# A second FFN computed channel-major from un-normalised rows, in a three-stage transformer block on eight cores

**Profiler page.** The page is one execution under the profiler, slowest core; times in us unless marked ns, Lnnn a source line. Parts: engine busy times, 40 slices in busy tenths (PEclk is TensorE's granted clock), DMA queues, the critical chain, the costliest instruction groups (busy, mean ns, idle before and its releaser), DMA issues.

```text
span 64.6 us, 1680 instructions; the slowest of 8 cores (61.5 to 64.6 us)
## 1 busy us (share of the span) xinstructions
PE 53.4 (83%) x627; PEld 32.3 (50%) x627; DVE 42.4 (66%) x185; ACT 29.7 (46%) x84; POOL 13.3 (21%) x26
## 2 busy tenths in 40 slices
PE   4997659998999675999897999879299499999750
PEld 1344233543975144876574665555265264546440
DVE  0075715499778718979980989838835689989510
ACT  0073500363225445995994769939240232154400
POOL 5212300698039425005200000000210002000000
PEclk9999985599999999999999999999999999999999
DMA  0749830000000000000000000000000000000011
GB/s 0 139 77 271 251 131 12 0 0 0 0 5 0 0 0 10 0 5 0 0 10 0 0 0 10 0 0 10 0 0 0 0 10 5 0 0 0 0 41 41
DMA packets 1880, 1.66 MB, mean 26 GB/s; under 512 B 336, under 2 KB 1616, under 8 KB 1872
## 3 DMA queue, kind: packets, MB, share of 16 engines
q1 hardware_dynamic: 1152, 0.95, 6.1%
q10 hardware_dynamic: 720, 0.60, 3.3%
HBM read 1.42 MB, written 0.13 MB: 24 GB/s over the span
## 4 chain that ended last, share of the span: by engine, by line
PE 50%; DVE 25%; DMA 11%; issue 5%; ACT 2%; POOL 2%; SPq 1%; DVEq 0%
DMA w<-in_w 11%; PE psum L916 9%; PE psum L805 7%; PE psum L902 6%; PE psum L825 5%; PE psum L810 4%; PE psum L938 4%; PE psum L945 4%; DVE a_sc L605 3%; PE psum L819 3%; PE psum L960 2%; DVE n_bnst L402 2%; DVE f_u L468 2%; DVE f_v L473 2%; DVE x L496 2%
## 5 line engine op out<-in xcount | busy, mean ns | idle before, releaser
L754 ACT ACTIVATE a_pr<-a_sc,a_mx 128x192 f32<-128x192 f32 x32 | 12.7, 447 | 3.8 <-DVE a_mx L605 3.8
L605 DVE CUSTOM_DVE_ANT_0 a_sc<-psum,bands 128x192 f32<-128x192 f32 x32 | 9.5, 353 | 4.7 <-PE psum L902 4.6
L831 PE MATMUL psum<-const-bfloat16-1.0 128*128 128x512 bf16 x33 | 10.7, 447 | 0.8 <-PEq L1097 0.8
L339 POOL TENSOR_TENSOR n_rstd<-n_ve,mhalf 128x1 f32<-128x1 f32 x6 | 3.8, 641 | 31.6 <-DVE n_ve L410 31.5
L805 PE MATMUL psum<-w,f_xnT 128*128 128x512 f32 (+1 forms) x12 | 6.8, 671 | 1.3 <-DMA w<-in_w 1.3
L916 PE MATMUL psum<-ident,a_pr 128*128 128x128 f32 x48 | 7.0, 280 | 0.1
L902 PE MATMUL psum<-k,qm 32*64 32x192 f32 x128 | 4.7, 346 | 1.7 <-DVE a_mx L605 1.0
L707 ACT ACTIVATE f_th<-f_u 128x512 f32<-128x512 f32 x5 | 3.2, 631 | 6.3 <-DVE f_u L468 6.3
L916 PEld LDWEIGHTS psum<-ident,a_pr 128*128 128x128 f32 x48 | 5.1, 140 | 1.8 <-issue 1.1
L468 DVE TENSOR_TENSOR f_u<-psum,f_sc 128x512 f32<-128x512 f32 x5 | 3.5, 692 | 3.5 <-PE psum L805 3.0
L712 ACT ACTIVATE f_hT<-psum 128x256 f32<-128x256 f32 x10 | 3.4, 383 | 5.1 <-PE psum L819 5.0
(11 more groups left out here) (76 smaller groups left out, 79.1 us busy)
## 6 DMA issues: line engine op xcount, KB each, us to landing
w<-in_w ACTq DMA_DIRECT2D x1, 259.5 KB, 7.6
w<-in_w ACTq DMA_DIRECT2D x2, 128.0 KB, 4.5
w<-in_w SPq DMA_DIRECT2D x2, 128.0 KB, 7.1
w<-in_w SPq DMA_DIRECT2D x1, 256.0 KB, 8.1
x<-in_x SPq DMA_DIRECT2D x1, 128.0 KB, 2.4
out<-x SPq DMA_DIRECT2D x2, 64.0 KB, 1.6
bands<-in_bands SPq DMA_DIRECT2D x1, 96.0 KB, 7.9
x<-in_x SPq DMA_DIRECT2D x1, 64.0 KB, 4.0
```

The lines of the kernel that those rows point to most:

```text
L339: nc.gpsimd.tensor_tensor(n.rstd[:, t, :], n.ve[:, t, :], m.mhalf[:, 0:1], ALU.pow).then_inc(n.s_rstd, 1)
L605: nc.vector.tensor_tensor_reduce(out=a.sc[:, pair, at], in0=a.score[i][:, 0:KEYS], in1=m.bands[:, head // H, :], scale=-HD ** -0.5, scalar ...
L754: nc.scalar.activation(a.pr[:, pair, e * KEYS:(e + 1) * KEYS], a.sc[:, pair, e * KEYS:(e + 1) * KEYS], ACT.Exp, bias=a.mx[:, head:head + 1 ...
L831: nc.tensor.matmul(m.idle_ps[bank][:, 0:columns], nc.const_aps.tensor(1.0, [P, P], BF16), nc.const_aps.tensor(1.0, [P, columns], BF16), st ...
```

**Old kernel.**

| what | value |
|---|---|
| timed runs | 65.06, 65.20, 65.22 us (median 65.20) |
| profiled execution, span of its slowest core (core 7) | 64.6 us |
| spans of all cores in it | 61.5 to 64.6 us |
| PE busy | 53.4 us (83%) |
| DVE busy | 42.4 us (66%) |
| ACT busy | 29.7 us (46%) |
| chain that ended last | PE 50%, DVE 25%, DMA 11%, issue 5% |
| granted PE clock, 40 slices of 1.6 us | 0.9 or more, but for slices 7 to 10: 0.8, 0.5, 0.5, 0.9 |

**Computes.**

```python
# x: (1, 2048, 128) float32; 16 heads of 8; 8 experts of 64, top 2
x = x + 0.5 * ffn(layernorm(x), gate_w, w1, w2, w3)
x = x + attention(layernorm(x), in_proj_w, in_proj_b, out_w, out_b)
x = x + 0.5 * ffn(layernorm(x), gate_w, w1, w2, w3)

def attention(x, ...):         # row i sees rows j with |i - j| <= 64
    q, k, v = split(x @ in_proj_w.T + in_proj_b)
    return softmax(where(|i - j| > 64, -inf, q k^T / sqrt(8))) v @ out_w.T + out_b

def ffn(x, gate_w, w1, w2, w3):
    scores = softmax(x @ gate_w)
    scale[t, e] = scores[t, e] if e is among the top 2 of row t else 0
    xs = scale.T[:, :, None] * x[None]
    h = silu(xs @ w1) * (xs @ w3)      # per expert
    return (h @ w2).sum(over experts)
```

**Change tried.** The second FFN is written anew for the rows' own x2. Its gate, w1 and w3 are multiplied on the chip by (I - 1/C), before attention, in the place of idle matmuls; three ACT copies bring the products to SBUF. x2 is transposed as it is and copied. The products with w1 and w3 have hidden channels on partitions and rows on columns (four 128-column matmuls each), with channels ordered so that partition p holds expert p mod 8. The scale (gate softmax, top-2 mark, 1/std) is written 16 times along 128 columns, transposed once on PE, and read from PSUM by both halves; its square likewise. The hidden layer is then h = (tanh(a s / 2) + 1) (a b s^2), already on partitions for w2, so the four transposes and their copies are gone. First FFN: same work, other order of channels. In the last quads PE's order, DVE's order and the PSUM banks change, and the idle matmuls of the end are gone.

```diff
 
     a.score = [bank[0], bank[1], bank[2], bank[3]]
     a.pT_ps = [bank[4][:, 0:3 * P], bank[5][:, 0:3 * P]]
-    a.ot_ps = bank[6][:, 0:2 * P]
+    a.ot_ps = [bank[i][:, 0:2 * P] for i in (6, 6, 6, 3)]
     a.ox = bank[7][:, 0:2 * P]
     a.oT_ps = bank[7][:, 0:P]
     a.pj = bank[7][:, 0:C]
 
-    n3.xnT_ps = [bank[i][:, 0:P] for i in (0, 2)]
-    f2.logits = [bank[i][:, 0:E] for i in (1, 3)]
-    f2.a = [bank[i] for i in (0, 2)]
-    f2.b = [bank[i] for i in (1, 5)]
-    f2.hT_ps = [[bank[i][:, 0:2 * P] for i in pair] for pair in ((0, 1), (2, 5))]
-    f2.y_ps = [bank[i][:, 0:C] for i in (0, 2)]
+    m.w1c_ps, m.w3c_ps = bank[2], bank[3]
+    m.gatec_ps = bank[6][:, 0:E]
+
+    f2.xT_ps = [bank[i][:, 0:P] for i in (0, 4)]
+    f2.logits = [bank[i][:, 0:E] for i in (1, 5)]
+    f2.a = [bank[i] for i in (2, 3)]
+    f2.b = [bank[i] for i in (6, 7)]
+    f2.scT = [bank[i][:, 0:P] for i in (0, 4)]
+    f2.sqT = [bank[i][:, 0:P] for i in (1, 5)]
+    f2.y_ps = [bank[i][:, 0:C] for i in (6, 7)]
 
...
-        nc.gpsimd.tensor_tensor(f.uu[:, t, :].rearrange("p (e f) -> p e f", e=E),
-                                f.u[:, t, :].rearrange("p (e f) -> p e f", e=E),
-                                f.sc[:, t, :].unsqueeze(2).broadcast_to([P, E, FH]), ALU.mult).then_inc(f.s_uu, 1)
+        nc.gpsimd.tensor_tensor(f.uu[:, t, :].rearrange("p (f e) -> p f e", e=E),
+                                f.u[:, t, :].rearrange("p (f e) -> p f e", e=E),
+                                f.sc[:, t, :].unsqueeze(1).broadcast_to([P, FH, E]), ALU.mult).then_inc(f.s_uu, 1)
...
     nc.gpsimd.affine_select(m.ident, m.ident, [[-1, P]], ALU.is_equal, 0.0, base=0, channel_multiplier=1
                             ).then_inc(m.ident_set, 1)
     nc.gpsimd.memset(m.mhalf[:], -0.5).then_inc(m.mhalf_set, 1)
...
         dve.wait_ge(a.s_x2, t + 1)
         stats(n3, m.x2, t)
         moments(n3, t)
-        centred(n3, m.x2, t)
         variance(n3, t)
+
+    def best(f, t):
+        largest(f, t)
+        places(f, t)
+        shift(n3, f, t)
...
+    def gate_places(f, t):
+        dve.wait_ge(f.s_topi, t + 1)
+        nc.vector.tensor_tensor(f.each[:, t], m.iota.unsqueeze(1).broadcast_to([P, 2, E]),
+                                f.topi[:, t, 0:2].unsqueeze(2).broadcast_to([P, 2, E]), ALU.is_equal
+                                ).then_inc(f.s_each, 1)
+        dve.wait_ge(f.s_each, t + 1)
+        nc.vector.tensor_tensor(f.both[:, t, :], f.each[:, t, 0, :], f.each[:, t, 1, :], ALU.add).then_inc(f.s_both, 1)
+        dve.wait_ge(f.s_both, t + 1)
+        dve.wait_ge(n3.s_rstd, t + 1)
+        nc.vector.tensor_scalar(f.hot[:, t, :], f.both[:, t, :], n3.rstd[:, t, :], None, ALU.mult).then_inc(f.s_hot, 1)
+
+    def gate_scales(f, t):
+        quotient(f, t)
+        dve.wait_ge(f.s_rsum, t + 1)
+        dve.wait_ge(f.s_hot, t + 1)
+        shape = [P, P // E, E]
+        nc.vector.scalar_tensor_tensor(f.sc[:, t, :].rearrange("p (r e) -> p r e", e=E),
+                                       f.ex[:, t, :].unsqueeze(1).broadcast_to(shape), f.rsum[:, t, :],
+                                       f.hot[:, t, :].unsqueeze(1).broadcast_to(shape), ALU.mult, ALU.mult
+                                       ).then_inc(f.s_sc, 1)
+
+    def gate_squares(f, t):
+        dve.wait_ge(f.s_sc, t + 1)
+        nc.vector.tensor_tensor(f.sq[:, t, :], f.sc[:, t, :], f.sc[:, t, :], ALU.mult).then_inc(f.s_sq, 1)
+
+    def chunks_of(ap):
+        return ap.rearrange("p (n q) -> p n q", q=P)
+
+    def for_chunks(ap):
+        return ap.unsqueeze(1).broadcast_to([P, 2, P])
+
+    def up_product(f, t):
+        dve.wait_ge(f.s_a_sb, t + 1)
+        dve.wait_ge(f.s_b, t + 1)
+        nc.vector.tensor_tensor(f.ab[:, t, :], f.b[t], f.a_sb[:, t, :], ALU.mult).then_inc(f.s_ab, 1)
+
+    def gated_half(f, t, i):
+        half = (LOWER, UPPER)[i]
+        dve.wait_ge(f.s_a_sb, t + 1)
+        dve.wait_ge(f.s_scT, t + 1)
+        nc.vector.tensor_tensor(chunks_of(f.u[:, t, half]), for_chunks(f.scT[t]), chunks_of(f.a_sb[:, t, half]),
+                                ALU.mult).then_inc(f.s_u[t], 1)
+
+    def weighted_half(f, t, i):
+        half = (LOWER, UPPER)[i]
+        dve.wait_ge(f.s_ab, t + 1)
+        dve.wait_ge(f.s_sqT, t + 1)
+        nc.vector.tensor_tensor(chunks_of(f.ww[:, t, half]), for_chunks(f.sqT[t]), chunks_of(f.ab[:, t, half]),
+                                ALU.mult).then_inc(f.s_ww[t], 1)
+
+    def turned_half(f, t, i):
+        half = (LOWER, UPPER)[i]
+        dve.wait_ge(f.s_th[t], i + 1)
+        dve.wait_ge(f.s_ww[t], i + 1)
+        nc.vector.scalar_tensor_tensor(f.hT[:, t, 2 * i:2 * i + 2, :].rearrange("p n q -> p (n q)"), f.th[:, t, half],
+                                       1.0, f.ww[:, t, half], ALU.add, ALU.mult).then_inc(f.s_h[t], 1)
...
             normalised(n2, m.x1, HALO)
+        if quad == 6:
+            outputs(1)
...
-        if quad in (4, 6):
-            outputs((quad - 4) // 2)
+        if quad == 4:
+            outputs(0)
         if quad == 7:
             third_stats(0)
     unit_outputs(2)
+    best(f2, 0)
     pair_transposed(14)
     outputs(2)
-    largest(f2, 0)
-    shift(n3, f2, 0)
-    places(f2, 0)
-    marked(n3, f2, 0)
+    gate_places(f2, 0)
     unit_outputs(3)
+    gate_scales(f2, 0)
     outputs(3)
-    both_marked(f2, 0)
-    quotient(f2, 0)
-    scales(f2, 0, 0)
-    gated(f2, 0)
+    gated_half(f2, 0, 0)
     third_stats(1)
-    linear(f2, 0)
-    product(f2, 0)
-    largest(f2, 1)
-    hidden_half(f2, 0, 0)
-    shift(n3, f2, 1)
-    places(f2, 1)
-    hidden_half(f2, 0, 1)
-    marked(n3, f2, 1)
-    both_marked(f2, 1)
-    quotient(f2, 1)
-    scales(f2, 1, 1)
-    gated(f2, 1)
-    linear(f2, 1)
-    product(f2, 1)
-    hidden(f2, 1)
+    gated_half(f2, 0, 1)
+    best(f2, 1)
+    gate_squares(f2, 0)
+    up_product(f2, 0)
+    gate_places(f2, 1)
+    gate_scales(f2, 1)
+    weighted_half(f2, 0, 0)
+    weighted_half(f2, 0, 1)
+    gated_half(f2, 1, 0)
+    gated_half(f2, 1, 1)
+    gate_squares(f2, 1)
+    turned_half(f2, 0, 0)
+    turned_half(f2, 0, 1)
+    up_product(f2, 1)
+    weighted_half(f2, 1, 0)
+    weighted_half(f2, 1, 1)
+    turned_half(f2, 1, 0)
+    turned_half(f2, 1, 1)
     residual(f2, m.x2, m.x3, 0)
     residual(f2, m.x2, m.x3, 1)
...
+        act.wait_ge(m.centred_ps, n)
+        nc.scalar.activation(out, ps, ACT.Copy).then_inc(m.centred, 1)
 
     def tanh(f, t):
...
+    weights_centred(m.w1c[:], m.w1c_ps, 2)
     transposed(n2, j.xnT[:, OUTER, :], OUTER)
     keys(OUTER, INNER, 1, slice(None))
+    weights_centred(m.w3c[:], m.w3c_ps, 3)
     act.wait_ge(j.s_q_ps, OUTER + 1)
     nc.scalar.activation(j.q[:], j.q_ps[OUTER], ACT.Identity, bias=m.bq).then_inc(j.s_q, 1)
...
+    def turned(f, t):
+        act.wait_ge(f.s_xT_ps, t + 1)
+        nc.scalar.activation(f.xT[:, t, :], f.xT_ps[t], ACT.Copy).then_inc(f.s_xT, 1)
+
+    def up_kept(f, t):
+        act.wait_ge(f.s_a, t + 1)
+        nc.scalar.activation(f.a_sb[:, t, :], f.a[t], ACT.Copy).then_inc(f.s_a_sb, 1)
+
+    def tanh_half(f, t, i):
+        half = (LOWER, UPPER)[i]
+        act.wait_ge(f.s_u[t], i + 1)
+        nc.scalar.activation(f.th[:, t, half], f.u[:, t, half], ACT.Tanh, scale=0.5).then_inc(f.s_th[t], 1)
+
...
     for quad in range(QUADS):
+        if quad == 7:
+            heads_transposed(0)
         exponential(2 * quad)
...
             keys(HALO, OUTER, 2, slice(None))
...
     exponentials(n3, f2, 0)
     heads_transposed(1)
-    tanh(f2, 0)
-    transposed(n3, f2.xnT[:, 1, :], 1)
+    up_kept(f2, 0)
+    tanh_half(f2, 0, 0)
+    turned(f2, 1)
+    tanh_half(f2, 0, 1)
     exponentials(n3, f2, 1)
-    hidden_transposed(f2, 0)
-    tanh(f2, 1)
-    hidden_transposed(f2, 1)
+    up_kept(f2, 1)
+    tanh_half(f2, 1, 0)
+    tanh_half(f2, 1, 1)
...
     def scores(quad):
         t, member = quad * QUAD // H, quad % GROUP
+        if quad == 0:
+            pe.wait_ge(m.centred, 3)
         pe.wait_ge(j.s_qm[t], (2 * member // GROUP + 1, 1)[t])
...
         if quad == 0:
             pe.wait_ge(f1.s_y, TILES)
-        elif quad % 2 == 0:
+        elif quad in (2, 4):
             pe.wait_ge(a.s_ot, u)
+        elif quad == 6:
+            pe.wait_ge(a.s_max, QUAD * QUADS)
...
-    idle(2, 1)
+    def centred_weights(out, weights, *halves):
+        for half in halves:
+            last = nc.tensor.matmul(out[:, half], m.centring[:], weights[:, half], start=True, stop=True)
+        return last
+
+    pe.wait_ge(m.centring_set, 1)
+    pe.wait_ge(f1.s_hT, 2 * OWN_TILES)
+    pe.wait_ge(f1.s_h, 2 * OWN_TILES)
+    centred_weights(m.w1c_ps, m.w1, LOWER)
     transpose(n2, INNER)
-    idle(3, 1)
+    pe.wait_ge(f1.s_u, TILES)
+    nc.tensor.matmul(m.gatec_ps, m.centring[:], m.gate, start=True, stop=True).then_inc(m.centred_ps, 1)
+    centred_weights(m.w1c_ps, m.w1, UPPER).then_inc(m.centred_ps, 1)
     pe.wait_ge(m.in_wa, 16)
     pe.wait_ge(n2.s_xnT, INNER + 1)
     project_keys(INNER)
     project_queries(INNER)
```

(184 more changed lines are left out.)

**After the run.** Run time went down by 2.6%.

The changed kernel takes 63.66 us (median), the kernel before, in the same sessions, 65.21 us. The ratio is 0.974, 95% interval 0.971 to 0.977: faster. Some executions have a lower granted clock on one die and take longer; ratios leave them out, so the medians stand a little high.

What follows compares the result with a forecast made beforehand. The prediction took the kernel's end as a chain, with DVE busy without pause from tile 1's x2 to the hidden layer. +0.5 - 1.5 - 0.4 = -1.4, a little back for the clock: 64.0 us, range 62.6 to 65.6.

Steps and rivals of the forecast that it cites:

- the front: Before the first scores: quad 0's scores wait for all three weight copies, the third on ACT; loss 0.5 us.
- the end of attention: Last quads up to tile 1's x2: the new order makes that x2 ready 1.5 to 1.9 us earlier, taken as 1.5.
- the tail: Tile 1's x2 to the end of the last product: 8.7 us against 9.1, gain 0.4.
- the discount for the clock: Whole kernel: a little of the summed -1.4 us given back for the clock, making 64.0 us.
- the wait for the division: End of attention: PE waited 0.56 us before tile 0's heads transpose; quad 7's scores now go ahead of it.
- an earlier x2 of tile 0: End of attention: tile 0's x2 comes about 0.9 us earlier, and its gate with it.
- the DVE congestion: End of attention: DVE, busy with tile 0's gate, copied the last unit's output at 50.39, though PE finished it at 49.14.
- only half of the last product: Tail: only half of the last product, which takes 1.09 us, follows the last DVE half.
- the rival forecast of 66.2 us: Before first scores and in last products: fewer idle matmuls, half clock, 2.5 us longer; slower by over 0.3%: chance 0.15.
- about 2 us without work near 57 us: Tail: DVE leaves PE about 2 us without work near 57, a possible loss without the idle matmuls.

**Why the prediction was right, and where its steps were not.**

**The outcome.** 64.0 us was forecast, in a range of 62.6 to 65.6; 63.66 us was measured. Direction and range held. Of the terms, the front was right, the end of attention was under-sized, the tail was over-sized, one loss was not seen, and the discount for the clock was for something that the changed kernel's profile does not show.

**The main cause.** The kernel is faster because of the new order at the end of attention; the new form of the FFN, put on top of that order, came out even. With the order alone put into the kernel before, on its old FFN, the time from a core's first scaled product to its end fell from 53.4 to 51.6 us, the changed kernel's own 51.6 (ratios to the kernel before 0.973 and 0.974). With the new FFN kept and only the order of quads 6 and 7 put back (the gate kept its new place), tile 1's x2 came 1.23 us later and the ratio was 0.998 (0.993 to 1.002). The form's account: 0.68 us earlier x2 and 0.06 us of shorter tail against 0.53 us and 0.15 us at the front. The form with none of the new order was not run.

**Front, forecast +0.5 us: right.** The first scores wait for the last of three weight copies on ACT, because it drains the PSUM bank (matmul output) that they write. The stage grew from 2.04 to 2.57 us. Without the centring and its copies it was 2.04 again, and the whole run was shorter by the same amount, so nothing later hid it.

**Not seen: +0.15 us in the first FFN.** Ordering the channels with the expert innermost also changed the first FFN's GpSimd product: rows of 8 scales instead of one scale over 64 neighbours. It takes 1.25 us instead of 1.02 (two in a row: 2.50 and 2.04). By the scheduling of that stage 0.45 us was lost (DVE's first hidden product starts 3.85 us after the first scaled product instead of 3.40), and 0.30 came back where 1/std on GpSimd no longer starts together with a DVE product and takes 0.53 us instead of 1.09. With the old pattern alone put back the stage was 0.17 us shorter. The change was described as the same work in another order of channels, and the forecast gave it no term.

That two such operations hold each other up is also what the Trainium skill states ("SBUF — State Buffer", section "SBUF: two separate sides"): GpSimd and a DVE operation with two SBUF inputs take a shared port pair for a whole instruction. The trace agrees in one direction with 1.09 against 0.53 us for 1/std, and in the other with DVE's product of 0.67 us drawn out to 1.67 while GpSimd's second product ran. It does not agree everywhere: in the changed kernel a DVE product started 0.13 us after 1/std on GpSimd (18.31 and 18.18 us), and both took their usual time, 0.69 and 0.53 us.

**End of attention, forecast -1.5 us: right in kind, 0.9 us too small.** Tile 1's x2 comes 27.05 us after the first scores, not 29.44: -2.39 us. Differences between runs split it into three:

- 1.23 us, with this part of the order alone in the kernel before: quad 7's scores issued ahead of tile 0's heads transpose, and tile 0's projection ahead of the value products. The forecast priced the wait for the division, 0.56 us, and an earlier x2 of tile 0 by about 0.9. In fact the heads transpose (0.26 us) left the path too, DVE's maxima of quad 7 start 0.97 us earlier, and the projection gave 0.25 more: x2 of tile 0 came 1.22 us earlier.
- 0.48 us more, with the rest of the order and a PSUM bank of its own for the last unit added: tile 0's gate product goes on PE ahead of quad 7's transposes, so that DVE is through with its search for the best experts when the last unit is ready. This is the DVE congestion that the forecast read correctly: 1.25 us between the last value product and its copy before the change (0.36 of them DVE stood idle for the gate product), 0.07 us after it.
- 0.68 us, the rest: the new FFN's form. The forecast did not price the transpose from raw x2, though the trace of the kernel before shows PE waiting for the centred rows. That line, and two of the changed kernel:

```profile
46.45 0.30 PE L797 MATMUL psum<-ident,n_xn 128*128 128x128 f32 x1 [1.34 <-DVE n_xn L420]
...
43.72 0.41 PE L1079 MATMUL psum<-a_pT,v 64*9 64x64 f32 x16
...
44.28 0.33 PE L1147 MATMUL psum<-ident,x 128*128 128x128 f32 x1
```

In the changed kernel PE is through with the value products at 44.13 and idle for 0.15 us only. With tile 0 centred on DVE again it waited 1.10 us, and tile 1's x2 came 0.95 us later. The difference of 0.27 is what the other new work ahead of that x2 took back. The trace suggests where, no run shows it: DVE has to finish half of tile 0's scaled product first, and sat idle 1.31 us for ACT's copy of its input.

On that half product the Trainium skill says that ScalarE's and VectorE's queues are strictly first in, first out ("PSUM — Partial Sum Buffer", section "Engine vs sequencer instructions"). The trace agrees: the projection of tile 1 was ready at 50.51 us, and DVE added it at 50.83, when the half product ahead of it was through.

The step that failed is the size: a wait was taken for the gain of moving the operation behind it, and the mean-removing weights were counted as a cost at the front only, though taking the mean off DVE's path to the transpose is what they are for.

**Tail, forecast 9.1 to 8.7 us: it hardly moved, 9.08 to 9.02.** On the slowest cores, DVE's path from tile 1's x2 to the end of its first hidden half grew from 6.97 us (53.17 to 60.14) to 7.75 (50.83 to 58.58): 0.78, where 0.6 was forecast. What follows it shrank from 2.13 us to 1.28 without transposes and copies: 0.85. The forecast added that only half of the last product would follow DVE's last half. That step was wrong: the product cannot start before the first half is there, it takes 1.14 us on PE, and DVE's second half is ready at 58.91 with 0.95 us of it still to come.

**The clock, the rival forecast of 66.2 us: it did not come.** The fear was that the granted clock falls without idle matmuls, both before the first scores and in the last products (2.5 us on top of the forecast's other terms, which makes 66.3). The forecast also saw PE about 2 us without work near 57 us; the longest such gap was 0.93 us. The changed kernel's trace shows 1.00, the 2.4 GHz level, in every stretch of the tail, though PE was busy only 1.15 to 1.77 of every 2.00 us there:

```profile
50.00:52.00 2.00, 1.77 (x13) 1.48 (x13) 1.41 (x6) 1.15 (x3) 0.08 (x1) 1.00 0.01 4
52.00:54.00 2.00, 1.15 (x10) 1.05 (x11) 1.81 (x10) 0.86 (x3) 0.47 (x1) 1.00 0.00 0
54.00:56.00 2.00, 1.55 (x12) 1.17 (x11) 1.96 (x8) 0.92 (x2) 0.00 (x0) 1.00 0.00 0
56.00:58.00 2.00, 1.46 (x9) 1.11 (x9) 1.97 (x6) 0.43 (x2) 0.00 (x0) 1.00 0.00 0
```

(Columns: the window, its length, busy time and count of PE, PE's weight loads, DVE, ACT and GpSimd, granted clock, DMA share, GB/s.) Before the first scores that profile shows 1.00 too, on all eight cores.

The runs beside it show that the fear was not empty. With tile 0 centred again, one core that was not the slowest had this in its tail:

```profile
50.00:52.00 2.00, 1.15 (x9) 0.94 (x10) 1.80 (x10) 1.17 (x5) 0.55 (x1) 1.00 0.01 4
52.00:54.00 2.00, 2.00 (x11) 2.00 (x11) 1.89 (x8) 0.15 (x2) 0.00 (x0) 0.50 0.00 0
```

After 1.15 us of PE work in 2.00 the clock fell to 0.50, the 1.2 GHz level, and the tail took 9.61 us instead of 9.02. Of the 40 cores profiled with the new tail, one more did so (9.71 us, without the centring of the weights); of the 24 with the idle matmuls in it, none. Likewise the clock fell to 0.50 just behind the first scores on two of the 32 cores with the centring products ahead of them (both in the run with GpSimd's old pattern, tile 0's x2 0.84 and 0.93 us later), and on none of the 32 without. Cores with as little work on PE mostly kept 1.00, and four falls are too few to show that the missing idle matmuls are their cause. Each cost 0.6 to 0.9 us on one core, not 2.5.

**Sum.** +0.53 + 0.15 - 2.39 - 0.06 = -1.77 us; the forecast had +0.5 - 1.5 - 0.4 and 0.2 for the clock. The 0.9 missing in attention was partly paid by the tail's 0.34 and the first FFN's 0.15, so 64.0 was nearer than its terms. The direction was reasoned; that the sum came so close is in part luck.

**What to carry to other kernels.**

When a change mixes a new form with a new order, put the order alone into the old kernel first: here it gave the whole gain, and the form on top of it broke even. When work that waits stands in PE's order ahead of work that others need, count not the wait alone but the wait, the waiting operation and what those others start earlier (0.56 us of wait was worth 1.23). And a small operation that ends a chain of statistics (0.29 us of centring) can hold another engine: PE waited 1.10 us with it and 0.15 without. Moving it into the weights pays by that wait (0.95 us here), while the copies that this takes have to be out of the way of the first user of their banks.
